# Edge products of a whole group in one burst, in two rounds over 64 features each

## What was changed

The turning of both halves' edge tiles, their copies, their products with W and the staging of both results all move into the first half-step of a group. The second half's turned tiles go through the PSUM bank that later takes that half's product, as the bank for turning holds only one half; this bank has to be staged for the group before first. The eight products of a group, each over 128 features, become sixteen, each over 64 features: eight with partitions 0 to 63, then, behind a wait for these on a semaphore, eight with partitions 64 to 127 that accumulate on them. ScalarE stages the second half in the same half-step instead of in the next group's first.

```diff
--- before.py
+++ after.py
@@ synchronisation
+        w_half = sem("half_of_features_multiplied")
...
@@ -480,6 +481,14 @@
         def sel_free(s, lag, fused):
             ring = SEL_RING if fused and s + lag < SEL_TURN + RING else RING
             return None if below(s, lag, ring) else s + (lag + 1 - ring)
+
+        def paired(g):
+            return in_fused[0] and g > 0
+
+        def e_bank(g, h):
+            return bank[H_BANK + 1] if h == 1 and paired(g) else bank[E_BANK]
+
+        in_fused = [False]
 
         def groups_without_window(eng):
             wide = eng.alloc_register("wide_groups")
@@ -849,11 +858,13 @@
             def turn_edges(g, k, u, h):
                 if h == 0:
                     pe.wait_ge(e_ready[k], u * 16 + 16)
-                if not below(2 * g + h, 0, 1):
+                if h == 1 and paired(g):
+                    pe.wait_ge(st_ready, 2 * g)
+                elif not below(2 * g + h, 0, 1):
                     pe.wait_ge(eT_ready, 2 * g + h)
                 for t in range(4):
                     j = 4 * h + t
-                    mm = pe.transpose(bank[E_BANK][:, t * P:(t + 1) * P], e_sb[:, k, j * D:(j + 1) * D], ident[:])
+                    mm = pe.transpose(e_bank(g, h)[:, t * P:(t + 1) * P], e_sb[:, k, j * D:(j + 1) * D], ident[:])
                 mm.then_inc(e_turned, 1)
 
             def a_mult(q):
@@ -954,22 +965,30 @@
                         pe.matmul(bank[H_BANK + h][:, t * D:(t + 1) * D], eT[h][:, t * P:(t + 1) * P], wc[:, 2, :],
                                   start=(t == 0), stop=False, skip_group_check=True)
 
-                def edges_times_w(g, k, h):
-                    if not below(g, 0, 1):
-                        pe.wait_ge(eT_ready, 2 * g + h + 1)
-                        pe.wait_ge(st_ready, 2 * g + h - 1)
+                def edges_times_w(g, k):
+                    if g > 0:
+                        pe.wait_ge(st_ready, 2 * g)
+                        for lo in range(0, P, P // 2):
+                            rows_of = slice(lo, lo + P // 2)
+                            for h in range(2):
+                                if lo == 0:
+                                    pe.wait_ge(eT_ready, 2 * g + h + 1)
+                                for t in range(4):
+                                    mm = pe.matmul(bank[H_BANK + h][:, t * D:(t + 1) * D], eT[h][rows_of, t * P:(t + 1) * P], wc[rows_of, 2, :],
+                                                   start=(lo == 0 and t == 0), stop=False, skip_group_check=True)
+                            if lo == 0:
+                                mm.then_inc(w_half, 1)
+                                pe.wait_ge(w_half, g)
+                    pe.wait_ge(hdt_made, g + 1)
+                    pe.wait_ge(w_ready[k], g // RING * 32 + 32)
+                    for h in range(2):
                         for t in range(4):
-                            pe.matmul(bank[H_BANK + h][:, t * D:(t + 1) * D], eT[h][:, t * P:(t + 1) * P], wc[:, 2, :], start=(t == 0), stop=False,
-                                      skip_group_check=True)
-                    if h == 0:
-                        pe.wait_ge(hdt_made, g + 1)
-                        pe.wait_ge(w_ready[k], g // RING * 32 + 32)
-                    for t in range(4):
-                        pick_t = hot_dT[k % 2][0:WR, (4 * h + t) * P:(4 * h + t + 1) * P]
-                        mm = pe.matmul(bank[H_BANK + h][:, t * D:(t + 1) * D], pick_t, win[0:WR, k, h, :], start=False, stop=(t == 3),
-                                       skip_group_check=True)
-                    mm.then_inc(h_done, 1)
-
+                            pick_t = hot_dT[k % 2][0:WR, (4 * h + t) * P:(4 * h + t + 1) * P]
+                            mm = pe.matmul(bank[H_BANK + h][:, t * D:(t + 1) * D], pick_t, win[0:WR, k, h, :], start=False, stop=(t == 3),
+                                           skip_group_check=True)
+                        mm.then_inc(h_done, 1)
+
+                in_fused[0] = True
                 ranks(0, 0)
 
                 def step(g, k, u):
@@ -981,8 +1000,9 @@
                                 pe.wait_ge(s_alo, NQ)
                             at = entry(pe, regs, blk_i, s + 1, NB - 1)
                         summing, selecting = not below(s, -2, 0), not below(s, 1, 0)
-                        if g > 0:
-                            turn_edges(g, k, u, h)
+                        if h == 0 and g > 0:
+                            turn_edges(g, k, u, 0)
+                            turn_edges(g, k, u, 1)
                         elif h == 0:
                             first_edges(0)
                             first_edges(1)
@@ -1000,7 +1020,8 @@
                             ranks_from_base(g + 1, slot(k, 1))
                         if selecting:
                             turn_selectors(s, c, True)
-                        edges_times_w(g, k, h)
+                        if h == 0:
+                            edges_times_w(g, k)
                         if selecting:
                             select_a(s, c, at)
                         for i in range(2 * t, min(2 * t + 2, NCC)):
@@ -1024,6 +1045,7 @@
                         if A_AT <= t < A_AT + NQ:
                             a_mult(t - A_AT)
                 every_group(step)
+                in_fused[0] = False
             with pe.Else():
                 pe.wait_ge(s_idx_f, 2)
                 pe.wait_ge(s_col, 1)
@@ -1142,7 +1164,7 @@
                 act.wait_ge(e_turned, 2 * g + h + 1)
                 if not below(g, 0, 1):
                     act.wait_ge(h_done, 2 * g + h - 1)
-                nc.scalar.copy(eT[h], bank[E_BANK][:]).then_inc(eT_ready, 1)
+                nc.scalar.copy(eT[h], e_bank(g, h)[:]).then_inc(eT_ready, 1)
 
             def stage_rows(g, k, h):
                 act.wait_ge(h_done, 2 * g + h + 1)
@@ -1190,23 +1212,26 @@
 
             act.wait_ge(s_wi, 1)
             with act.If_eq(groups_without_window(act), 0):
+                in_fused[0] = True
+
                 def step(g, k, u):
                     for h in range(2):
                         s, c, q, r = pair_of(g, h)
-                        copy_edges(g, h)
                         t = 2 * g + h
+                        if h == 0:
+                            copy_edges(g, 0)
+                            copy_edges(g, 1)
                         if A_AT < t <= A_AT + NQ:
                             a_mid(t - A_AT - 1)
-                        if h == 1:
+                        if h == 0:
                             number_rows(g, k, u)
                         if not below(s, 1, 0):
                             copy_selT(s, c)
                         if not below(s, 0, 0):
                             squares(s, c)
-                        if h == 0 and not below(g, 0, 1):
-                            stage_rows(g - 1, slot(k, -1), 1)
-                        if h == 1:
+                        if h == 0:
                             stage_rows(g, k, 0)
+                            stage_rows(g, k, 1)
                         if not below(s, 0, 0):
                             roots(s, c)
                         if A_AT < t <= A_AT + NQ:
@@ -1214,7 +1239,7 @@
                         if A_AT <= t < A_AT + NQ:
                             a_high(t - A_AT)
                 every_group(step)
-                stage_rows(NG - 1, (NG - 1) % RING, 1)
+                in_fused[0] = False
             with act.Else():
                 for q in range(NQ):
                     a_high(q)
```

## What the kernel has to compute

```python
# x: 6250 x 128, edge_attr: 100000 x 128, W: 384 x 128, all float32; src, dst: node indices
msg_in = concatenate([x[row], x[col], edge_attr], axis=-1)   # 100000 x 384
h = msg_in @ W + b
h = (h - mean(h)) * rsqrt(var(h) + 1e-5) * gamma + beta
msg = relu(h)
out = segment_sum(msg, row, num_segments=6250)
x = layernorm(x + out)
```

## Baseline

| what | value |
| --- | --- |
| time, median of 3 runs | 1244.5 us (1243.86 to 1245.97) |
| the profiled execution: its own time | 1244.12 us |
| the profiled execution: span in the trace | 1242.3 us |
| mean granted TensorE clock | 0.951 |
| TensorE busy (PE) | 995.3 us, 80% |
| VectorE busy (DVE) | 928.2 us, 75% |
| ScalarE busy (ACT) | 710.0 us, 57% |
| GpSimd busy (POOL) | 778.3 us, 63% |

### One profiled run, no edit

How to read it: one execution, slowest core, us unless ns; L and a number is a source line. 1 busy time by engine, 2 the same in 40 slices (tenths; PEclk the granted TensorE clock), 3 DMA queues, 4 the chain that set the end, 5 groups by cost and what they waited for, 6 DMA issues and landing times.

```text
span 1242.3 us, 36181 instructions
## 1 busy us (share of the span) xinstructions
PE 995.3 (80%) x9913; PEld 862.3 (69%) x9914; DVE 928.2 (75%) x2787; ACT 710.0 (57%) x2814; POOL 778.3 (63%) x810
## 2 busy tenths in 40 slices
PE   6779987997778878888887888878887888577784
PEld 5646767886777767777776777777777877566651
DVE  7663546997777778777777777777777777589987
ACT  3313455775656556555665566555555656467765
POOL 0163676777777777777777777777777777700030
PEclk9786998999999999999999999999998999789998
DMA  8696878876666666666666677666666665333303
GB/s 223 188 202 140 184 186 206 225 203 181 191 191 188 192 190 194 185 185 190 190 187 187 185 190 192 188 187 191 188 187 191 192 188 137 107 96 88 93 18 103
DMA packets 192458, 215.22 MB, mean 173 GB/s; under 512 B 51350, under 2 KB 141802, under 8 KB 192272
## 3 DMA queue, kind: packets, MB, share of 16 engines
q1 hardware_dynamic: 166236, 160.39, 51.4%
q0 software_dynamic: 25088, 51.83, 11.8%
q10 hardware_dynamic: 948, 0.79, 0.3%
HBM read 144.85 MB, written 68.06 MB: 171 GB/s over the span
## 4 chain that ended last, share of the span: by engine, by line
DVE 18%; POOL 17%; issue 17%; DMA 15%; PE 14%; ACT 11%; DVEq 3%; SPq 3%; ACTq 0%; POOLq 0%
POOL rows L683 17%; DMA rows<-p,pos_idx 12%; ACT late L1183 6%; DVE late L1580 5%; PE bank L962 4%; DVE room L1564 3%; DVEq L493 2%; ACT turn L1145 2%; PE bank L856 1%; DVE room L1556 1%; PE bank L916 1%; PE bank L869 1%; DVE late L1589 1%; PE bank L940 1%; DMA tabB<-room 1%
## 5 line engine op out<-in xcount | busy, mean ns | idle before, releaser
L683 POOL DMA_INDIRECT rows<-p,pos_idx x784 | 762.4, 972 | 323.5 <-issue 282.5
L1183 ACT ACTIVATE late<-room 128x128 f32<-128x128 f32 x864 | 256.2, 298 | 301.7 <-DVE room L1564 295.9
L1580 DVE SCALAR_TENSOR_TENSOR late<-room,late,floor 128x128 f32<-128x128 f32 x864 | 245.4, 346 | 0.4 <-issue 0.3
L962 PE MATMUL bank<-wc,turn 128*128 128x128 f32 x1552 | 234.8, 297 | 11.4 <-ACT turn L1145 7.6
L916 PE MATMUL bank<-late 128*128 128x129 f32 x1472 | 206.4, 284 | 22.2 <-DVE late L1580 21.6
L962 PEld LDWEIGHTS bank<-wc,turn 128*128 128x128 f32 x1552 | 198.9, 200 | 33.5 <-ACT turn L1145 28.4
L916 PEld LDWEIGHTS bank<-late 128*128 128x128 f32 x1472 | 184.0, 196 | 30.9 <-DVE late L1580 28.2
L940 PE MATMUL bank<-room 128*128 x2592 | 199.1, 225 | 0.0
L1556 DVE TENSOR_TENSOR room<-room,bank 128x129 f32 x432 | 124.0, 287 | 72.9 <-issue 51.5
L1175 ACT COPY room<-bank 128x512 bf16<-128x512 bf16 x216 | 126.8, 587 | 88.7 <-PE bank L930 83.1
L940 PEld LDWEIGHTS bank<-room 128*128 128x128 bf16 x2592 | 167.5, 101 | 4.9 <-issue 0.2
(11 more groups left out here) (240 smaller groups left out, 1233.7 us busy)
## 6 DMA issues: line engine op xcount, KB each, us to landing
p<-in_edge_attr_dram SPq DMA_DIRECT2D x98, 512.0 KB
room<-rows SPq DMA_DIRECT2D x256, 129.0 KB
near_bc<-near SPq DMA_DIRECT2D x98, 256.0 KB
late<-rows SPq DMA_DIRECT2D x176, 129.0 KB
rows<-p,pos_idx POOLq DMA_INDIRECT x784
win<-tabB SPq DMA_DIRECT2D x196, 31.5 KB
rows<-fill SPq DMA_DIRECT2D x24, 193.5 KB, 6.6
tabB<-room SPq DMA_DIRECT2D x12, 384.0 KB, 3.0
```

The costliest lines, as they stand in the source:

```text
L683: nc.gpsimd.indirect_dma_start(rows_ap, bass.IndirectOffsetOnAxis(pos_idx[:, k, j:j + 1], 0), stage[:, k, j, :], None).then_inc(st_free[k] ...
L962: pe.matmul(bank[H_BANK + h][:, t * D:(t + 1) * D], eT[h][:, t * P:(t + 1) * P], wc[:, 2, :], start=(t == 0), stop=False, skip_group_check ...
L1183: a = nc.scalar.activation(junk[b2][:, j, :], pre[b2][:, j, :], ACT.Square, accum_out=ssq[:, b2, j:j + 1])
L1580: a = nc.vector.scalar_tensor_tensor(msg_room[:, b2, j, 0:D], pre[b2][:, j, :], rstd[:, b2, j:j + 1], floor[:], ALU.mult, ALU.max)
```

## Timing with the edit

Change in run time: +11.0%.

The changed kernel takes 1381.5 us (median of 9 runs, 1374.4 to 1387.5) against 1244.3 us for the kernel before. The ratio is 1.110, with a 95% interval from 1.107 to 1.113, so the change costs about 137 us. The profiled execution took 1378.2 us, with a span of 1376.3 us.

The account below looks back on a forecast made before the run. GpSimd's scatters paced the kernel before; TensorE's added work and waits were to lengthen groups to about 11.1 us. The sum was 1244.5 + 87 + 18 = 1349.5 us, so 1350 us, range 1290 to 1405 us.

Parts of the forecast that it names:

- The scatters set the pace, 10.1 us a group, and TensorE, busy for 8.1 us of it, has 2.0 us of slack: Long stretch of groups with pairs: GpSimd's scatters take 10.1 us per group of eight; TensorE, 80.5% busy, has about 2.0 us slack.
- A product costs by its 128 moving columns, not by the 64 or 128 features it sums over: Edge products on TensorE: 0.235 us each, set by 128 moving columns, which stay 128 when the contraction is cut to 64.
- 1.9 us of products and 0.2 us for the wait, 2.1 us a group: TensorE's burst: eight more products add 1.9 us a group, and emptying the array between the rounds an estimated 0.2 us.
- TensorE's work rises to 10.2 us, just over the scatters' pace: TensorE per group: 8.1 + 2.1 = 10.2 us of work if it never waited, against GpSimd's 10.1 us.
- 0.8 to 1 us of waits, from both copies of edge tiles ahead of the burst and from late roots: ScalarE queues both edge-tile copies before the burst, and VectorE's roots follow both halves' staging: 0.8 to 1 us a group.
- A group of 11.1 us, so 87 us over 87 groups: Long stretch: each group takes about 11.1 us in place of 10.1 us, adding 87 us over 87 groups.
- 18 us more in the first groups: First eleven groups and those up to 300 us: TensorE is 88 to 89% busy, so most of 2.1 us is lost; 18 us added.
- The drain does not change: End of the kernel: the drain was predicted unchanged, with nothing added to the sum.
- The strongest way to the other side, a half price for a product over 64 features: Rival: products over 64 features cost half, TensorE stays at 8.1 us, time about 1243 us; within 0.2% had chance 0.02.

## Afterwards

### Why the prediction was right, and where its steps missed

The main cause: TensorE's own chain for a group, which had to spare some 3 us under the scatters' 10.2 us, grew to 11.4 us and took over the pace. The rounds over 64 features added 2.3 us of work, and the new order laid two rests open that cost 1.8 us by the starts of the instructions. It needs both parts of the change. With the new order alone the kernel took 1241 us and with the rounds alone 1289 us, against 1246 us before; the two together took 1381 us. In the steady stretch a group took 10.23 us with the order alone, 10.14 us with the rounds alone and 11.42 us with both. Between the profiled executions the change cost 134 us: 98 us in the 81 groups from group 16 on, 24 us before them and 12 us behind.

The forecast of 1350 us, in a range from 1290 to 1405, held the 1381.5 us. Point by point:

- **The scatters set the pace, 10.1 us a group, and TensorE, busy for 8.1 us of it, has 2.0 us of slack.** The pace is right: 10.22 us over 81 groups. The 8.1 us are about 0.9 us too many, because the busy share counts modelled ends: a selection stands there with 0.85 us, and the next instruction can start 0.70 us after it. With the rounds alone, in the old order, TensorE never rested and took 10.12 us for a group, of which 2.9 us were the rounds. So it needed 7.2 us before and had 3.0 us of slack.
- **A product costs by its 128 moving columns, not by the 64 or 128 features it sums over.** Right, and shown: with sixteen products over 128 features the burst took 3.95 us, with sixteen over 64 it took 4.08 us, with eight over 128 it took 1.84 us. Here the Trainium skill agrees, in "TensorE: Matmul & The Clock Gate", section "Why this matters for your kernels": a single product over 32 rows takes the time of one over 128, and the gain lies in running such tiles at once. This kernel never has two such tiles at once, as all products of a round use the same 64 partitions and the second round waits for the first.
- **1.9 us of products and 0.2 us for the wait, 2.1 us a group.** The burst grew by 4.08 - 1.84 = 2.24 us, and 0.10 us more went ahead of it. The 0.2 us were a guess without a row behind it; the wait was 0.25 us by the weight loads. Missing in the sum was the change between 128 and 64 rows, some 0.23 us a group or 22 us in all, most of what the kernel gained (35 us, and 31 us between the profiled executions) when its sixteen products were taken over 128 features instead of 64. The Trainium skill has it in "TensorEngine Tiling (Array Packing)", section "Key Properties": changing the tiling mode drains the TensorE. The traces agree: around the products over 64 rows the weight load no longer runs ahead, which cost 0.10 us before them and 0.13 us behind them.
- **TensorE's work rises to 10.2 us, just over the scatters' pace.** Too high. Without its rests the changed kernel's TensorE needs 9.6 us, under the scatters' 10.2 us. The work alone would not have changed the pace.
- **0.8 to 1 us of waits, from both copies of edge tiles ahead of the burst and from late roots.** This step failed in its reason, and its size was low by half: the rests cost 1.8 us. TensorE never waited for the edge tiles' copies in the steady stretch. The roots did come late, and VectorE waited 226.8 us for them from 300 to 1100 us, but off the path. What TensorE waited for, 0.78 us in each group by the profile and 0.94 us by the starts, was ScalarE's copy of the second half's turned selectors: the edge products that used to cover it had moved to the first half-step. With only those selectors turned ahead of the sums, the kernel took 1299 us, 82 us less, although VectorE still waited 147 us for the roots from 300 to 1000 us (198 us before that swap). Another rest stood at each group's start, 0.48 us in the mean and 0.44 us after that swap, some 0.9 us by the starts; the profile names no releaser for it, and its cause was not tried.
- **A group of 11.1 us, so 87 us over 87 groups.** Measured: 11.42 against 10.22 us, 98 us over the 81 groups from group 16 on, for which the forecast had 81 us. That 11.1 us came so near is in part luck: 0.9 us too much of TensorE's work stood against 0.9 us too little of its rests, and 0.2 us were missing in the rounds.
- **18 us more in the first groups.** With the 1 us each of groups 11 to 15 the forecast had up to 23 us before group 16, and 24 us were measured. But this is a difference of two parts that the forecast did not tell apart. With one round in the first 16 groups the changed kernel took 1345 us, 36 us less. By the traces, group 16's first scatter came 31 us earlier for that, and 7 us earlier than in the kernel before: the new order gave these 7 us back.
- **The drain does not change.** It does by this count: 12 us more pass between the last group's first scatter and the end. Before, TensorE was 22 us ahead of the scatters there; once it sets the pace, it is 2.4 us ahead, and less of the aggregation can be done by then. This reason was read from the traces and not tried.
- **The strongest way to the other side, a half price for a product over 64 features.** It did not happen: sixteen products over 64 features took 4.08 us, where eight over 128 took 1.84 us.

The sum was 31 us short: 17 us in the 81 groups from group 16 on, 1 us before them and 12 us behind; the rest lies between the profiled executions and the medians.

### What to carry to other kernels

Slack on an engine is spent once: a change that costs nothing alone (the new order, 1241 us) and one that costs a third of the loss (the rounds, 1289 us, and nothing when kept out of the first 16 groups) cost 137 us together, since only what exceeds the pace-setter's period counts. Before work is gathered into a burst, ask which round trip it covered where it stood: here 0.78 us of a copy on another engine lay open once the products between its two ends had gone, and moving the sums into the gap closed it. Read what an engine needs from the starts of its instructions in a stretch where it never rests (7.2 us here), and not from its busy share under another engine's pace (8.1 us). Splitting a contraction in two rounds more than doubled the products' cost here, from 1.84 to 4.08 us, as the moving columns stayed the same, and it gave nothing back.

### What the runs showed of the hardware beyond what was expected

- A change between products over 128 (or 126) rows and over 64 rows keeps the next weight load from running ahead: about 0.10 us before and 0.13 us behind the burst.
- The wait of TensorE for its own product costs 0.25 us between the weight loads, whether these have 64 or 128 rows.
- The idle time that the profile shows ahead of a matmul understates what the wait costs: 0.78 us were shown, the start came 0.94 us later than without a wait, and with the wait gone the group was 0.96 us shorter by the starts of the scatters.
- Early in every kernel the granted clock falls to its lower level (0.50, which is 1.2 of 2.4 GHz) for part of the time. With the rounds from the start in the old order TensorE was busy for 117.2 of the 120 us from 80 to 200 us, and the granted clock there was 0.60. In the kernel before it was busy for 108.3 us at 0.84, and with the rounds from group 16 on for 109.4 us at 0.84. Whatever sets it, 120 us at 0.60 in place of 0.84 hold 29 us less of full-speed clock, which is a large part of the 48 us by which the first scatter of group 16 came late. But a lower mean clock does not by itself make group 16 late: with the new order alone it was 0.77 in this window, and group 16 came 5 us earlier than in the kernel before. The clock itself was not varied in a run, so this stays a reading of the records.
- With the rounds from group 16 on in the old order, TensorE had more to do and the kernel was 0.6% faster (0.994, 0.991 to 0.997), as was the new order alone (0.995). A group took 10.16 and 10.23 us against 10.22. Why was not tried.
